# Last layer of a four-layer graph network: the turned tile handed on by PSUM bank, a quad's division and additions spread over three steps

**Profile.** The page is one execution under the profiler, slowest core; times in us unless marked ns, Lnnn a source line. Parts: engine busy times, 40 slices in busy tenths (PEclk is TensorE's granted clock), DMA queues, the critical chain, the costliest instruction groups (busy, mean ns, idle before and its releaser), DMA issues. The chain is left out here.

```text
span 1199.0 us, 16578 instructions
## 1 busy us (share of the span) xinstructions
PE 1095.7 (91%) x6102; PEld 711.6 (59%) x6102; DVE 918.9 (77%) x1665; ACT 723.0 (60%) x913; POOL 106.2 (9%) x147
## 2 busy tenths in 40 slices
PE   6999999969989958999999999969989999999996
PEld 5666655547855533444445444436558888888885
DVE  6999956156557896989898987954558888888885
ACT  3324766136557654377788876734157777777774
POOL 3000142000013003700000000000000000000000
PEclk9999999989989987999999999979999999999999
DMA  4000000030040002012011100000021101111002
GB/s 161 6 1 1 1 1 2 1 140 1 1 97 2 1 0 67 24 61 106 31 46 46 46 25 4 1 0 1 9 57 33 33 1 33 34 33 33 1 1 86
DMA packets 25268, 36.84 MB, mean 31 GB/s; under 512 B 11986, under 2 KB 13316, under 8 KB 25190
## 3 DMA queue, kind: packets, MB, share of 16 engines
q1 hardware_dynamic: 25190, 35.78, 10.2%
HBM read 25.39 MB, written 2.70 MB: 23 GB/s over the span
## 5 line engine op out<-in xcount | busy, mean ns | idle before, releaser
L63 PE MATMUL wide<-arena 128*128 128x512 f16 (+9 forms) x2172 | 431.7, 352 | 15.4 <-DVE arena L1023 6.2
L63 PEld LDWEIGHTS wide<-arena 128*128 128x128 f16 (+4 forms) x2172 | 246.8, 121 | 173.2 <-issue 26.1
L1894 PE MATMUL wide<-arena 125*65 125x512 f32 (+1 forms) x480 | 181.0, 513 | 0.0
L1473 PE MATMUL wide<-ident,arena 125*125 125x125 f32 (+3 forms) x954 | 131.4, 284 | 24.4 <-DVE arena L1432 15.5
L809 ACT ACTIVATE arena<-arena,b 125x1250 f32<-125x1250 f32 x80 | 106.7, 1336 | 54.5 <-PE wide L1894 53.7
L1473 PEld LDWEIGHTS wide<-ident,arena 125*125 125x125 f32 (+3 forms) x954 | 115.1, 185 | 37.9 <-ACT arena L918 16.6
L1366 DVE TENSOR_TENSOR arena<-wide,arena 125x1250 f32<-125x1250 f32 x80 | 116.7, 1459 | 26.4 <-PE wide L1882 25.4
L903 ACT ACTIVATE arena<-wide 125x1000 f16<-125x1000 f32 x80 | 80.8, 1010 | 76.3 <-PE wide L1473 76.3
L1894 PEld LDWEIGHTS wide<-arena 125*65 125x65 f32 x480 | 63.0, 137 | 100.7 <-issue 94.2
L1432 DVE SCALAR_TENSOR_TENSOR arena<-wide,arena 125x1000 f16<-125x1000 f32 x80 | 95.9, 1199 | 28.8 <-ACT arena L903 28.8
L918 ACT ACTIVATE arena<-arena,neg_max,unit 125x1250 f32<-125x1250 f32 x80 | 114.3, 1429 | 5.3 <-DVE neg_max L1459 5.3
(11 more groups left out here) (276 smaller groups left out, 1319.5 us busy)
## 6 DMA issues: line engine op xcount, KB each, us to landing
arena<-rows_kept SPq DMA_DIRECT2D x15, 625.0 KB, 5.4
arena<-arena SPq DMA_DIRECT2D x48, 156.2 KB, 3.0
arena<-in_L_gnn_W SPq DMA_DIRECT2D x3, 1024.0 KB, 7.7
x_nm<-in_x SPq DMA_DIRECT2D x2, 1250.0 KB
out<-x_nm SPq DMA_DIRECT2D x1, 2187.5 KB
arena<-in_L_gnn_W_l SPq DMA_DIRECT2D x1, 1024.0 KB, 5.4
arena<-in_L_gnn_W_r SPq DMA_DIRECT2D x1, 1024.0 KB, 8.0
arena<-in_L_gnn_Wk SPq DMA_DIRECT2D x1, 1024.0 KB, 5.2
```

What stands on the lines that cost most here:

```text
L63: mm = pe.matmul(ps[0:rows, lo:hi], lhsT, rhs[:, lo:hi], start=start, stop=stop, skip_group_check=True)
L1473: return pe.transpose(dst, src, ident[0:k, 0:k])
L1894: m = pe.matmul(psW[1][0:VA, lo:hi], v_gat[0:ROWS, t, h, :], row_of(n)[:, lo:hi], start=(t == 0), stop=(t == TILES - 1))
```

**Timings so far.**

| what | value |
|---|---|
| median of 3 runs | 1202.69 us (1200.68 to 1204.84) |
| the profiled execution's own time, its span | 1200.75 us, 1199.0 us |
| TensorE busy, whole span | 1095.7 us (91%) |
| VectorE busy, whole span | 918.9 us (77%) |
| ScalarE busy, whole span | 723.0 us (60%) |
| L903, ScalarE, 125x1000 | x80, 1010 ns each, 76.3 us idle before them |
| L918, ScalarE, 125x1250 exponential | x80, 1429 ns each |
| L1456, VectorE, 125x1250 | 1450 ns each |
| L1432, VectorE, 125x1000 | x80, 1199 ns each, 28.8 us idle before them |

**Reference program.**

```python
h = jnp.maximum(_layernorm(x, axis=-1), 0.0)
x = x + _L3_gnn_ref(h, batch0, edge_index, L3_gnn_W)
...
n, H, scaling = x.shape[0], 8, 64 ** (-0.5)
q, k, v = jnp.split(x @ W, [512, 1024], axis=-1)
q = (q * scaling).reshape(n, H, 64); k = k.reshape(n, H, 64); v = v.reshape(n, H, 64)
aw = jnp.einsum('ehf,ehf->eh', q[src], k[dest])
m = jax.ops.segment_max(aw, src, num_segments=n)
e = jnp.exp(aw - m[src])
denom = jax.ops.segment_sum(e, src, num_segments=n)
alpha = e / denom[src]
out = jax.ops.segment_sum(alpha[:, :, None] * v[dest], src, num_segments=n)
return out.reshape(n, 512)
```

**Patch.** The turned tile's first two banks (blocks 0 to 3 and 4 to 7) were handed on together by one semaphore count; now each of the two has its own count, its own copy on ScalarE and its own rest on VectorE, and TensorE waits for each bank apart before it writes it again. The third bank (two blocks) is handed on as before. The two small operations that make a quad's division weights now come one step ahead of its first additions, two of the four additions follow in the next step, and the other two come two steps later; before, all six came in one step. The last two quads still make all four additions together. The whole diff:

```diff
--- before.py
+++ after.py
@@ -897,10 +897,11 @@
 
                     pair, s = n // 2, n % 2
                     dst = turned[pair % 2][0:ROWS, :, s, :]
-                    act.wait_ge(S["turned3a"], n + 1)
-                    if s == 0:
-                        after(act, "pv3_full", pair - 1)
-                    act.mul(dst[:, 0:8, :].rearrange("p (b c) i -> p b c i", b=2), turned_a, UP).then_inc(S["hi3a"], 1)
+                    for b in range(2):
+                        act.wait_ge(S["turned3a"], 2 * n + b + 1)
+                        if s == 0 and b == 0:
+                            after(act, "pv3_full", pair - 1)
+                        act.mul(dst[:, 4 * b:4 * b + 4, :], turned_a[:, b, :, :], UP).then_inc(S["hi3a"], 1)
                     act.wait_ge(S["turned3b"], n + 1)
                     act.mul(dst[:, 8:10, :], turned_b, UP).then_inc(S["hi3b"], 1)
 
@@ -1427,24 +1428,32 @@
 
                     dst = turned[n // 2 % 2][0:ROWS, :, :, :]
                     s = n % 2
-                    wide = lambda i: dst[:, 0:8, i, :].rearrange("p (b c) i -> p b c i", b=2)
-                    dve.wait_ge(S["hi3a"], n + 1)
-                    stt(wide(2 + s), turned_a, UP, wide(s), ALU.mult, ALU.subtract).then_inc(S["lo3a"], 1)
+                    for b in range(2):
+                        four = slice(4 * b, 4 * b + 4)
+                        dve.wait_ge(S["hi3a"], 2 * n + b + 1)
+                        stt(dst[:, four, 2 + s, :], turned_a[:, b, :, :], UP, dst[:, four, s, :], ALU.mult, ALU.subtract).then_inc(S["lo3a"], 1)
                     dve.wait_ge(S["hi3b"], n + 1)
                     stt(dst[:, 8:10, 2 + s, :], turned_b, UP, dst[:, 8:10, s, :], ALU.mult, ALU.subtract).then_inc(S["lo3b"], 1)
 
-                def add_quad(q):
-
-                    dve.wait_ge(S["folded3"], 2 * q + 2)
+                def quad_weights(q):
+
+                    dve.wait_ge(S["exp3_made"], QUAD * q + QUAD)
                     rd = den3[0:ROWS, QUAD * q:QUAD * q + QUAD]
                     done(ts(rd, rd, 0.5, unit[0:ROWS, 3:4], ALU.max, ALU.mult))
                     done(dve.reciprocal(rd, rd))
-                    for i in range(QUAD):
+
+                def add_some(q, those):
+
+                    dve.wait_ge(S["folded3"], 2 * q + 2 + those[0] // 2)
+                    for i in those:
                         h, t = divmod(QUAD * q + i, TILES)
                         own = x_nm[0:ROWS, t, DH * h:DH * h + DH]
                         at = 512 + DH * (QUAD * (q % 2) + i)
                         m = stt(own, small[0:ROWS, at:at + DH], den3[0:ROWS, QUAD * q + i:QUAD * q + i + 1], own, ALU.mult, ALU.add)
-                    m.then_inc(S["acc_read"], 1)
+                    if those[-1] == QUAD - 1:
+                        m.then_inc(S["acc_read"], 1)
+
+                last = H * TILES // QUAD - 1
 
                 dve.wait_ge(S["log_set"], 2 * TILES)
                 for n in range(H * TILES + 2):
@@ -1459,11 +1468,17 @@
                         ts(neg_max[0:ROWS, t:t + 1], mcol[0:ROWS, t:t + 1], unit[0:ROWS, 2:3], CAP, ALU.mult, ALU.min).then_inc(S["max3_made"], 1)
                     if n == 1:
                         projected_low(2 * KD - 1)
-                    if n >= 9 and (n - 9) % QUAD == 0 and (n - 9) // QUAD < H * TILES // QUAD - 1:
-                        add_quad((n - 9) // QUAD)
+                    q, i = divmod(n - 8, QUAD)
+                    if q >= 0 and i == 0:
+                        quad_weights(q)
+                    if q >= 0 and i == 1:
+                        add_some(q, range(QUAD) if q == last - 1 else range(2))
+                    if q >= 0 and i == 3:
+                        add_some(q, range(2, QUAD))
                     if 2 <= n < H * TILES + 2:
                         lower(n - 2)
-                add_quad(H * TILES // QUAD - 1)
+                quad_weights(last)
+                add_some(last, range(QUAD))
             phase_end(dve, 3)
 
 
@@ -1971,10 +1986,11 @@
 
                     row = row3[n % ROWS3]
                     pe.wait_ge(S["exp3_made"], n + 1)
-                    after(pe, "lo3a", n)
-                    for j in range(8):
-                        m = turn(block_at(psW[1], ROWS, j), row[0:ROWS, j * ROWS:(j + 1) * ROWS], ROWS)
-                    m.then_inc(S["turned3a"], 1)
+                    for b in range(2):
+                        after(pe, "lo3a", 2 * n - 1 + b if n else 0)
+                        for j in range(4 * b, 4 * b + 4):
+                            m = turn(block_at(psW[1], ROWS, j), row[0:ROWS, j * ROWS:(j + 1) * ROWS], ROWS)
+                        m.then_inc(S["turned3a"], 1)
                     after(pe, "lo3b", n)
                     for j in range(8, TILES):
                         m = turn(block_at(psW[1], ROWS, j), row[0:ROWS, j * ROWS:(j + 1) * ROWS], ROWS)
```

**Outcome.** New time over old: 0.9851, so faster.

The changed kernel takes 1182.36 us (1178.96 to 1185.06), the kernel before, in the same comparison, 1201.68 us (1198.06 to 1204.84). The ratio is 0.9851, 95% interval 0.9829 to 0.9873.

The account below looks back on a forecast made before the run. The prediction took TensorE as the limit after the change, with a ceiling of 13.0 x 80 / 75 = 14 us; three quarters of it, 10.5 us, with nothing given back, led to 1192 us, range 1186 to 1199 us.

Parts of the forecast that it names:

- this ring: Where the change acts: transposes wait 12.1 us for VectorE's rest, the rest 24.6 for ScalarE's copy, the copy 70.7 for transposes.
- the quad's step: Step with a quad holds VectorE 1.24 us, next transposes wait 0.67 us; spreading gives about 0.4 us in each of three steps.
- TensorE as the limit afterwards: After the change TensorE, at 3.54 us of its own work a step, sets the pace, with VectorE just under it.
- hardly any slack: VectorE's busy time becomes about 3.5 us a step, just under TensorE's 3.54; so three quarters of the ceiling, 10.5 us, was forecast.
- the price: Splitting adds an instruction's fixed part per step: about 0.15 us on VectorE's rest, about as much on ScalarE.
- the ceiling of 14 us: Most the loop could gain: TensorE's 13.0 us lost ahead of the transposes, times 80 / 75.
- nothing given back later: At the kernel's end: none of the 10.5 us gain is lost afterwards, because this loop ends the kernel.
- The way to the other side: VectorE, with 0.15 us and a semaphore wait more per step, becomes slowest at 3.8 us: 6 us more, 1209 us; slower 0.05.

**Why the prediction was wrong in size and right in direction.**

**The main cause.** In the loop of the last layer the transposes of a tile, ScalarE's copy and VectorE's rest formed a ring 3.54 us long around one set of PSUM banks, and every fourth step a lump of 1.24 us of VectorE's small operations stretched it to a step of 4.30 us. TensorE's own work is shorter than that. The change took away both holds and left TensorE without a pause: 3.76 us a step became 3.46 us, and the loop 23.4 us shorter. For the loop both parts are needed: with the bank split alone a step took 3.58 us, with the quad's operations spread alone 3.60 us. The whole kernel took 1194.8 us with the spread alone, but 1181.7 us with the split alone, no more than the changed kernel's 1182.4: added to the split, the spread shortened the loop by 8.1 us more (280.7 to 272.6 us), but it also put off the large store of the result and so made the time from the last addition to the end 6.9 us longer (5.6 to 12.5 us). Handing forward by bank is enough to open the ring: with both banks given back to TensorE together the kernel took 1183.7 us. Whether giving back by bank alone would have done it too is not shown.

**Right: where the time was lost.** The prediction named this ring, and the quad's step as the one that stretches it most, and TensorE as the limit afterwards. In the changed kernel the chain that ended last, 1045 to 1060 us, runs through TensorE alone, and the 22.0 us that the rest waited for the copy from 900 to 1150 us became 0.7. That VectorE would have hardly any slack was right too: a step of VectorE without a quad's operations is 3.11 us where nothing holds it (the shortest distance between two row maxima), and with a quad's 1.24 us in every four steps that makes an estimate of 3.11 + 1.24 / 4 = 3.42 us a step, against TensorE's 3.46.

**Right in kind, too high in size: the price.** An extra 0.15 us a step was charged to VectorE for the split. Two halves of the rest took 1.25 us together where one took 1.19, and two halves of the copy 1.07 us where one took 1.00: 0.06 and 0.07 us, less than twice the listed duration of a half. VectorE's busy time per step was 0.9814 x 3.46 = 3.40 us, not 3.5, and had been 0.9042 x 3.76 = 3.40 us before. The quarter of the gain that was held back for its lack of slack was not lost.

**Wrong, the step that failed: the ceiling of 14 us.** The prediction took what TensorE loses in the loop as 13.0 us, scaled it to 14 us for 80 steps as the most that could be gained, and forecast three quarters of it. TensorE lost about 24 us, and the loop gave 23.4. The 13.0 us were read from the idle time ahead of the transposes' matmul rows, and TensorE's busy share, 94.97 of 100 us, seemed to bear them out with 3.54 us of work of its own per step, where it is 3.46. A matmul's end in these records is modelled and lies behind the time at which the next one can start: ten transposes that start at 1047.67 us in the changed kernel are shown 1.31 us long, yet the matmuls behind them start 1.14 us after them. So each pause shows shorter than it is. With the spread alone TensorE showed 99.37% busy and a step still took 3.60 us, 0.14 more than in the changed kernel with the same matmuls. The rows of the weight loads show the pause in full. In the step with a quad whose transposes were shown to wait 0.67 us, their weight loads waited 0.92 us:

```profile
1053.38 1.17 PEld L1473 LDWEIGHTS wide<-ident,arena 125*125 125x125 f32 x10 [0.92 <-ACT arena L918]
```

Their waits in the kernel before, 900 to 1150 us (66.5 steps of 3.76 us), and with the spread alone, 900 to 1130 us (64 steps of 3.60 us):

```profile
PEld wide L1473 <- ACT arena L918: 14.7, 16, 0.9
PEld wide L1473 <- issue: 5.0, 17, 0.3
```

```profile
PEld wide L1486 <- issue: 9.7, 33, 0.3
```

(14.7 + 5.0) / 66.5 = 0.30 us a step, which is 3.76 - 3.46 (ahead of the matmul rows the same 250 us show 11.5 us, 0.17 a step), and 9.7 / 64 = 0.15 us a step, 3.60 - 3.46 but for 0.01. The releasers named there are not the real ones (the exponential that these transposes need lies two steps back in the program), but the sums are right. This holds for the weight loads of the transposes, where the wait lies; those of the scores (L63) show 17.1 us idle ahead of them in these 250 us before and 18.8 us after, without a pause of TensorE. Over 80 steps 0.30 us is 24 us, which the loop then gave. The busy share of the weight loads tells the same without any idle time. The rows of 1000 to 1100 us with the split alone and with the spread alone (the columns after the span are TensorE's matmuls and its weight loads):

```profile
1000.00:1100.00 100.00, 99.09 (x785) 85.14 (x784) 95.84 (x211) 83.08 (x155) 0.00 (x0) 1.00 0.14 30
```

```profile
1000.00:1100.00 100.00, 99.37 (x779) 84.19 (x777) 93.83 (x183) 78.44 (x126) 0.00 (x0) 1.00 0.13 28
```

The weight loads were busy 80.56% of 3.76 us before, 87.65% of 3.46 us after, 85.14% of 3.58 us with the split alone, 84.19% of 3.60 us with the spread alone: 3.03 to 3.05 us of weight loads per step each time, so their share follows the pace where that of the matmuls does not (94.97%, 100%, 99.09%, 99.37%). The share without a pause is not 100% but 87.65% for this mix of matmuls.

The Trainium skill, Perfetto Trace Analysis, section Identifying the Most-Contended Engine, has this rule: the busy share of the matmuls is no good measure of how close TensorE is to its limit, and its headroom is to be judged by the share of peak FLOPs used and by the busy share of the weight loads. With that the traces agree as to the weight loads, with the four pairs above. The page's reason is that pipelined instructions look smaller in the trace; here they look larger, 1.31 us against the 1.14 us until the next matmuls start.

**Wrong: nothing given back later.** The prediction argued that the loop ends the kernel. The result's stores end it. The last two additions of the quad that releases the 2187.5 KB store were put two steps later while the steps grew shorter, and the store came to set the end: 12.5 us passed from the last addition to the end of the span, against 5.5 before. With that one quad added in its old step and nothing else changed, the kernel took 1175.5 us instead of 1182.4.

**The sum, redone.** In the profiled executions: 23.4 us from the loop, 2.6 us from the steps after it, where the same ring turns without scores, 2.8 us in earlier code that the change does not touch, less 7.0 us for the store: 21.8 us of span. The first row maximum came between 877.8 and 883.3 us in the six kernels traced although the code ahead of it is the same in all, so the 2.8 us are put down to scatter. Without them it is 19.0 us, beside 19.3 us between the medians.

**The way to the other side did not come.** Slower was thought possible if VectorE, with more to do, became the slowest at 3.8 us a step. VectorE's own step is about 3.42 us, not 3.8, by the estimate above. The margin to TensorE's 3.46 us is thin: with both banks given back together the chain that ended last, 1045 to 1060 us, ran through VectorE alone, and the time was 1183.7 us.

**What to carry to other kernels.**

Where tiles pass from TensorE to ScalarE to VectorE and back through one set of PSUM banks, add up once around the ring and compare it with TensorE's own step; if the ring is longer, handing on by bank shortens it, here for about 0.07 us per extra instruction. Take TensorE's room from the idle time ahead of the weight loads of the matmuls that wait, and from how the weight loads' busy share moves, not from its matmul rows. Before work is moved to a later step, look at what its semaphore releases: a store that needs 24 us to the end hung on one quad here, and moving it cost 6.8 us, a quarter of what would have been gained.

**What the runs showed of the hardware.**

- TensorE wrote a second PSUM bank of the turned tile while ScalarE read the first: in the changed kernel the first copy of a tile starts 0.68 us after the first of ten transposes, which span 1.31 us. These are the rows of one step, all engines:

```profile
1047.67 1.31 PE L1488 MATMUL wide<-ident,arena 125*125 125x125 f32 x10
1048.35 1.07 ACT L904 ACTIVATE arena<-wide 125x500 f16<-125x500 f32 x2 [0.94 <-PE wide L1488]
...
1048.81 0.81 PE L2007 MATMUL small<-arena 125*128 125x250 f16 x6
```

  The Trainium skill, PSUM — Partial Sum Buffer, section Summary: rules for kernel authors, asks for this: to read PSUM while a matmul runs, use a different bank (or at least another quadrant) and guard each bank by a semaphore. The trace agrees: from the first transpose to the matmuls behind the ten it took 1048.81 - 1047.67 = 1.14 us with the copy beside them, and 1050.42 - 1049.28 = 1.14 us in a step of the kernel before, where the copy waited for eight of them.
- Two halves of a VectorE or ScalarE operation on PSUM cost less than twice one's listed duration: on VectorE 671 ns each but 1.25 us for both, on ScalarE 588 ns each but 1.07 us for both.
- TensorE's work without pauses is 1050.96 - 1047.67 = 3.29 us in a step without a fold and 1054.59 - 1050.96 = 3.63 us in one with a fold, 3.46 on average, at full granted clock:

```profile
1050.96 1.25 PE L1488 MATMUL wide<-ident,arena 125*125 125x125 f32 x10
...
1054.59 1.31 PE L1488 MATMUL wide<-ident,arena 125*125 125x125 f32 x10
```

- While the large store ran, the DMA engines moved 125 GB/s and were busy a third of the time (0.33), while the three engines computed.
